# Loading x in two pieces on one queue, and ten warm-up products

## What was changed

The first two loads of x become one of 256 KB with one semaphore. The band and the constants move from ScalarE's queue to SyncE's, behind x and ahead of xn; W stays on ScalarE's queue, alone. `project(0)` waits for the whole own half. One warm-up product is added.

```diff
-    N_WARM = 9
+    N_WARM = 10
...
         def _(sp):
-            sp.dma_start(xT[:, 0:HALF], xt_d[:, 0:HALF]).then_inc(x_in0, 16)
-            sp.dma_start(xT[:, HALF:OWN], xt_d[:, HALF:OWN]).then_inc(x_in1, 16)
+            sp.dma_start(xT[:, 0:OWN], xt_d[:, 0:OWN]).then_inc(x_in, 16)
             sp.dma_start(xT[:, OWN:], xt_d[:, OWN:]).then_inc(x_in2, 16)
+            sp.dma_start(bias[:, T_BAND:T_BAND + N_BAND], band_d).then_inc(band_in, 16)
+            sp.dma_start(const[:], const_d).then_inc(const_in, 16)
             sp.dma_start(xn[:], xn_d).then_inc(xn_in, 16)
...
                 if part == 0:
                     pe.wait_ge(wb_in, 16)
-                    pe.wait_ge(x_in0, 16)
-                if part == 1:
-                    pe.wait_ge(x_in1, 16)
+                    pe.wait_ge(x_in, 16)
...
         def _(act):
             act.dma_start(wb[:], wb_d).then_inc(wb_in, 16)
-            act.dma_start(bias[:, T_BAND:T_BAND + N_BAND], band_d).then_inc(band_in, 16)
-            act.dma_start(const[:], const_d).then_inc(const_in, 16)
```

More of the change, by code:

```diff
@@ L179, in dve_lo @@
             return sum(p in DVE_LO for p in range(q + 1))
-        wb_in, x_in0, x_in1, x_in2, band_in, const_in, xn_in, up_in, dn_in, sel_in, out_done = (sem(n) for n in (
-            "wb_in", "x_in0", "x_in1", "x_in2", "band_in", "const_in", "xn_in", "up_in", "dn_in", "sel_in", "out_done"))
+        wb_in, x_in, x_in2, band_in, const_in, xn_in, up_in, dn_in, sel_in, out_done = (sem(n) for n in (
+            "wb_in", "x_in", "x_in2", "band_in", "const_in", "xn_in", "up_in", "dn_in", "sel_in", "out_done"))
         (pool_step, const_ok, up_ok, dn_hi_ok, dn_lo_ok, half_ok, rstd_ok, h_lo_ok, fill_ok, rstd2_ok, zero_ok, x_lo_ok,
```

## The program it belongs to

```python
def reference(x, W, b, gate_w, gate_b, shared_*, experts_*):   # x: 4 x 1024 x 128, f32
    f = x @ W + b
    e = einsum('bsd,btd->bst', f, f) + distance_bias          # 0.01 * min(|s - t|, 10)
    x = layernorm(x + einsum('bst,btd->bsd', softmax(e), f))
    # 16 experts of width 64, two of them chosen for each row, and one shared expert
    return layernorm(x + mlp(x, shared) + sum_of_two_experts(x))
```

## The kernel as it stood

| what | value |
|---|---|
| time, median of 3 runs | 63.31 us (63.03 to 63.96) |
| the profiled execution: time, span of its slowest core (5) | 63.77 us, 62.0 us |
| spans of the 8 cores | 58.3, 61.1, 59.7, 61.0, 58.7, 62.0, 58.6, 60.5 us |
| TensorE busy | 51.0 us, 82% of the span |
| chain that ended last, share of waiting for xT | 11% |

### Its profile

One profiled execution on the slowest core, in us unless ns is written; L12 is line 12 of the kernel. 1 busy time (PEld: TensorE's weight loads), 2 busy tenths in 40 slices (PEclk: granted clock), 3 DMA queues, 4 the chain that ended last, 5 costly groups with the idle time before them and its releaser, 6 DMA issues.

```text
span 62.0 us, 970 instructions; the slowest of 8 cores (58.3 to 62.0 us)
## 1 busy us (share of the span) xinstructions
PE 51.0 (82%) x305; PEld 40.3 (65%) x305; DVE 36.5 (59%) x103; ACT 30.4 (49%) x63; POOL 30.6 (49%) x52
## 2 busy tenths in 40 slices
PE   4993099999979999798899899959999996999000
PEld 1330043778868999697798799949855785798000
DVE  0002003327879934993493769989569999944930
ACT  0633011402799666896446716649857083440230
POOL 6300003999998960049949960442734349500710
PEclk9999955558999999999999999999999999999999
DMA  0687999871000000000000000000000000000022
GB/s 0 135 126 195 311 340 361 302 261 62 0 0 0 0 0 0 0 11 0 0 0 0 0 5 0 11 5 0 0 0 0 5 0 0 0 0 0 0 85 85
DMA packets 1733, 3.56 MB, mean 58 GB/s; under 512 B 192, under 2 KB 1216, under 8 KB 1600
## 3 DMA queue, kind: packets, MB, share of 16 engines
q1 hardware_dynamic: 1296, 3.15, 16.3%
q10 hardware_dynamic: 432, 0.36, 2.8%
HBM read 3.24 MB, written 0.26 MB: 57 GB/s over the span
## 4 chain that ended last, share of the span: by engine, by line
PE 43%; DVE 18%; ACT 12%; DMA 11%; issue 8%; POOL 2%; POOLq 1%; SPq 1%; DVEq 0%
DMA xT_sb<-xt 11%; PE ps L370 5%; ACT h_hi L689 5%; PE ps L454 5%; PE ps L457 4%; PE ps L455 4%; DVE pT_lo L815 4%; DVE h L931 3%; PE ps L403 2%; PE ps L561 2%; ACT x L657 2%; ACT h L642 2%; DVE ps L834 2%; PE ps L417 2%; PE ps L421 2%
## 5 line engine op out<-in xcount | busy, mean ns | idle before, releaser
L454 PE MATMUL ps<-x1T_hi,up_hi 128*128 128x256 f32 (+1 forms) x30 | 9.4, 314 | 0.7 <-issue 0.7
L457 PE MATMUL ps<-x1T_lo,up_hi 128*128 128x256 f32 (+1 forms) x30 | 9.0, 299 | 0.0
L455 PE MATMUL ps<-x1T_hi,up_lo 128*128 128x256 f32 (+1 forms) x30 | 8.9, 296 | 0.0
L797 DVE SCALAR_TENSOR_TENSOR fT_lo<-ps,wb_sb,fT_hi 128x256 fp32r<-128x256 f32 (+1 forms) x3 | 1.7, 573 | 10.9 <-ACT fT_hi L638 10.9
L677 ACT ACTIVATE sg<-ps 128x256 f32<-128x256 f32 (+1 forms) x14 | 5.8, 411 | 4.4 <-PE ps L457 3.7
L642 ACT ACTIVATE h<-scored,nmax 128x1024 f32<-128x1024 f32 x4 | 4.6, 1157 | 4.8 <-DVE nmax L808 4.8
L283 POOL TENSOR_TENSOR up_lo<-up_raw,up_hi 128x256 fp32r<-128x256 f32 (+1 forms) x9 | 6.3, 704 | 0.7
L454 PEld LDWEIGHTS ps<-x1T_hi,up_hi 128*128 128x128 f32 x30 | 5.7, 189 | 1.1 <-issue 1.1
L370 PE MATMUL ps<-xT_sb,wb_sb 128*128 128x256 f32 (+1 forms) x6 | 4.0, 762 | 2.7 <-DMA xT_sb<-xt 2.7
L314 POOL TENSOR_TENSOR h_lo<-h,h_hi 128x512 fp32r<-128x512 f32 x3 | 4.3, 1434 | 3.8 <-ACT h_hi L689 3.8
L925 DVE TENSOR_TENSOR h<-sg,ps 128x256 f32<-128x256 f32 (+1 forms) x11 | 5.0, 459 | 1.6 <-ACT sg L677 1.5
(11 more groups left out here) (134 smaller groups left out, 128.8 us busy)
## 6 DMA issues: line engine op xcount, KB each, us to landing
up_raw<-up SPq DMA_DIRECT2D x1, 1088.0 KB, 11.2
dn_raw<-dn SPq DMA_DIRECT2D x1, 576.0 KB, 12.2
xn_sb<-xn SPq DMA_DIRECT2D x1, 512.0 KB, 8.2
xT_sb<-xt SPq DMA_DIRECT2D x2, 128.0 KB, 5.0
xT_sb<-xt SPq DMA_DIRECT2D x1, 256.0 KB, 7.4
out<-res SPq DMA_DIRECT2D x2, 128.0 KB, 1.7
const_sb<-const ACTq DMA_DIRECT2D x1, 160.0 KB, 7.5
sel_raw<-sel SPq DMA_DIRECT2D x1, 128.0 KB, 11.8
```

Of the source, the lines that this page charges most:

```text
L454: pe.matmul(dst, up_hi[:, u, :], x1T_hi[:, a:e], start=True, stop=False)
L455: pe.matmul(dst, up_lo[:, u, :], x1T_hi[:, a:e], start=False, stop=False)
L457: return pe.matmul(dst, up_hi[:, u, :], x1T_lo[:, a:e], start=False, stop=True)
```

## Forecast, written ahead of the run

The prediction took the arrival of x to bound the start: slowest span 62.0 - 1.1 (landing) - 0.9 (clock) = 60.0 us, with the time about 1.6 us above, given as 61.5 us, range 60.0 to 63.1.

## Timing with the edit

Faster: a run takes 6.5% less time than it did.

The kernel after takes 59.41 us (median of 4 runs, 59.2 to 59.62) where the kernel before takes 63.50 us (63.03 to 63.96): a ratio of 0.935, 95% interval 0.925 to 0.944. In these runs TensorE was granted a mean clock of 0.97 or more on every core; two later groups of runs met a lower clock, and the experiments say what that changed.

The account below looks back on a forecast made before the run.

Parts of the forecast that it names:

- the rest of the kernel runs behind the second half of x: On every core: the rest follows the product on x's second half, 51.1 us on core 0, 52.9 on core 5.
- The landing term: Second half of x on the slowest core: lands 1.1 us sooner, near 7.9, with band and constants out of its way.
- The clock term: TensorE on the slowest core: about 0.9 us back of 1.8 us lost to the clock halved after idling for x.
- the tenth warm-up product shortens the idle time: TensorE before the projections: one more warm-up product (0.43 us) shortens the idle gap; no separate gain was given.
- the band and the constants come later, but in time: Loads moved behind x: they land later but are wanted only after the first scores; no cost was given.
- a single load might wait for its slowest piece: Rival at the start: `project(0)` can't start at 4.4 us, TensorE idles, clock halves, time stays about 63.4 us; no own chance.
- The last step, from the span to the time: Whole kernel: the time stands about 1.6 us above the 60.0 us span, giving 61.5 us.

## Looking back

### Why the forecast had the side right and the size wrong

**The main cause.** The last of x came in 3 us earlier on the slowest core because the band and the constants no longer travelled beside it. With these two put back on ScalarE's queue, the second, and the rest of the change kept, the kernel took 62.45 us and x landed as late as 8.1 us; with the change whole it takes 59.41 us and x lands by 6.0 us. With this move alone, made to the kernel before, x landed by 6.6 us, and the four cores that were granted the full clock in its trace ended at 57.3 to 57.8 us, against 56.8 to 57.4 us for the same four with the whole change and 58.6 to 62.0 us before. Over all runs the cores with a mean clock above 0.9 took 57.6 us on average with the move alone, 57.3 us with the whole change and 60.0 us before.

**That the rest of the kernel runs behind the second half of x: right, up to a point.** From the start of its product to the end it is 51.1 us on the cores that wait for it and keep the full clock: 7.21 to 58.3 us before, 6.01 to 57.1 us after, 8.14 to 59.2 us with the band and the constants back on ScalarE's queue, 7.40 to 58.5 us with the own half in two loads. After the change most cores no longer wait for x: on six of the eight the last wait before the projections is for W.

**The landing term, 1.1 us for the last of x, was the step that failed.** The latest start of the product on the second half moved from 9.06 to 6.01 us: 3.0 us, nearly three times the forecast. On core 5 itself the second half landed at 9.0 us before and by 5.3 us after, and its product, which W holds back now, starts 3.5 us earlier (9.06 to 5.58 us). Two things were missed.

- The two loads beside x cost it more than was taken. With the move alone the latest start is 6.60 us, so the move brings 2.5 us. The forecast divided the 256 KB by the GB/s of the page, which gave it 0.8 to 2 us, and took 1.1 without a reason; the upper end would have come closer. The packets show how the queues shared. By 5 us, on the mean of the eight cores, the kernel before had moved 335 packets on SyncE's queue, which carries x, and 294 on ScalarE's, and the move alone 482 and 144: the total is the same (628 and 626), and the turns went to x. The Trainium skill's page DMA: Bandwidth & Descriptors, section "Queues, rings and completion order", says that each DMA engine takes turns between the queues it has work for, a packet at a time; the near-equal counts of the kernel before agree. That such turns, and not bytes, set the landing is a reading, not shown.
- The rows of the own half were put at nothing. With one load a packet of it carries 2 KB where it carried 1 KB, and by 5 us SyncE's queue had moved 0.63 MB on the mean of the cores with the whole change, 0.54 MB with the move alone and 0.37 MB before. That part is worth about 0.9 us by one run at full clock (60.32 us with the own half in two loads); over all runs, cores with a mean clock above 0.9 took 57.8 us with two loads and 57.3 us with one.

**The clock term, 0.9 us back of the 1.8 us that core 5 lost by a lower clock, was short.** The span of core 5 fell by 4.8 us (62.0 to 57.2) and its product on the second half came 3.5 us earlier, so that 1.3 us of the 1.8 came back. Behind the start no core fell to half clock any more: all were granted 1.0 from 4 to 12 us. Core 5 ends 51.6 us behind that product and not 51.1; from about 13 to 16 us it was granted 0.81. The link of this loss to the wait and to the listed clock is looser than forecast: with the band and the constants back on ScalarE's queue core 6 waited 2.58 us for x and kept the full clock, and on core 1 of the kernel before 52.8 us followed the second half (8.29 to 61.1 us) at a listed clock of 1.000.

**That the tenth warm-up product shortens the idle time: it counts for more than that.** With nine products and the rest of the change, seven of 18 cores with a mean clock above 0.9 ended at 59.2 to 59.6 us; with ten, none of 36 ended above 57.8 us. (With the own half in two loads none is above 58.8 us, with nine products or ten.) In a trace of nine products two of the slow cores took 3.78 us for projections that take 1.99 us elsewhere. What makes them slow stays open: another core waited longer ahead of its projections (1.42 us against 0.85) and wasn't slow.

**That the band and the constants come later, but in time: half right.** By issue plus time to landing, the band came 0.3 to 1.1 us later on six cores, and 1.3 and 2.2 us earlier on cores 1 and 5 (on core 5 at 5.7 us against 8.0). The constants came 0.5 to 2.7 us earlier on six cores (on core 5 at 6.5 us against 9.2) and within 0.1 us of before on cores 0 and 6. Both were in time: VectorE's step on the first scores waited for TensorE on all eight cores, not for the band. That step needs the band, though: issued only once x had landed, the band held it up for 5.24 us, and the kernel took 66.31 us.

**That a single load might wait for its slowest piece: it didn't happen.** All of x was in by 6.0 us on every core, and W, not x, was what the first product waited for.

**The last step, from the span to the time,** was put at about 1.6 us; it is 1.7 to 1.8 us in every run, and 60.0 and 1.6 make 61.6, not 61.5.

**What stays open.** In another group of runs the whole change took 61.88 us at a granted clock of 0.81 against 63.91 us before, so that the gain was 2.0 us and not 4.1. That is near the time forecast, but not for the forecast's reason: the four cores that kept the full clock in that group's runs ended at 56.7 to 57.8 us, as in the runs of 59.41 us. Why the clock stayed up in those was not found.

### What to carry to other kernels

Loads on a second queue are not free riders: while the first product waits for one tensor, the packets of another queue share the way with it (294 against 335 here), so put on the second queue only what that product needs as well, and the rest behind it in the order of use, but not so late that its own user waits. Count the packets of each queue up to the landing as well as the bytes; bytes over a GB/s from the middle of the page's values priced this move too low. And give each core its own sum: a late load is paid twice where TensorE's clock falls during the wait, as on core 5 here.

### What the hardware showed that was not expected

- A granted clock of 0.81, between the two levels of 1.2 and 2.4 GHz, from 10 to 12 us to the end of the work on most of the cores that have it. It shows in the products: on the slowest cores the 30 products of the line `up_hi` by `x1T_hi` took 342 ns each there, 313 ns at full clock, and the kernel after had spans of 58.9 to 60.0 us in place of 56.8 to 57.4. The traces of the kernel before and of the one with band and constants beside x, whose cores start on the second half of x some 2 us apart, did not show it; six of the seven traces in which x was early and the scores came at once did on some cores, that of the 59.41 us kernel only on cores 4 and 5 from about 13 to 16 us. That cores in step bring it is a reading, not shown; three of the five runs with band and constants beside x had it too, each on two cores.
- It comes in pairs. In all 29 runs in which a core's mean clock was below 0.9, the low cores were whole pairs: 0 and 1, 2 and 3, 4 and 5, or 6 and 7. The two cores of a pair also compute the same sequence here, so the runs don't show whether the chip or the data makes the pair.
- The Trainium skill's page TensorE: Matmul & The Clock Gate, section "Seeing it yourself", tells of a limiter that takes a whole die to 13/16 of the clock once three of its cores run dense products. The level agrees (0.81). The extent doesn't: with nine products cores 2 and 3 were granted 0.843 and 0.835 on average while cores 0 and 1 of the same four were at 0.991 and 0.981.
- The granted clock in the rows isn't the whole truth. With nine products the rows give core 1 a clock of 1.00 from 5 to 9 us, while its projections took 3.78 us against 1.99. Core 1 of the kernel before, listed at 1.000, was as slow as core 5 in its first score product: 1.42 us on both, 0.79 on core 0. Durations of like products tell more.
